# One-hot tiles five groups ahead of the sums, and six columns by TensorE in the first layer of a graph network

## The chip, the cores and the metric

The kernel runs on one core of one Trainium2 chip. The metric is the device time of one execution in microseconds (us), taken as the median of three runs. All names and line numbers below are those of the kernel before, unless the text says otherwise.

## The reference

Four graph layers run one after the other on 3125 nodes with 64 features and 103,125 edges that are sorted by their target node. Every layer fetches for each edge the features of its source node (`x[src]`), makes something of them, and reduces over the edges of each target. Between layers there is a normalization over the features.

```python
x = _layernorm(x + _L0_gnn_ref(x, edge_attr_64, ...))   # h_edge = (x[src] + bond) @ W, softmax per target, 2 heads
x = _layernorm(x + _L1_gnn_ref(x, edge_attr_3, ...))    # sum over 4 Gaussian weights of x[src]
x = _layernorm(x + _L2_gnn_ref(x, deg_isqrt, ...))      # maximum over x[src] * weight
x = _layernorm(x + _L3_gnn_ref(x, edge_index, ...))     # softmax per target, 1 head
```

## The kernel before

The edges are padded and laid out as 128 partitions with 810 columns each. The columns are worked on in 45 groups of 18 (`NG`, `G`). In each group the source features come by two ways. GpSimd gathers 13 columns in the first layer (layer 0) and 11 in layers 1 to 3 by one indirect DMA a column (`gather_group`, L521). The other columns, 5 in layer 0 and 7 later (`C`), come by TensorE: VectorE compares a row of quotients (source number divided by 5) with the node numbers and so makes five one-hot tiles (`hot_tile`, L1050); TensorE multiplies each with the features, split into three bf16 parts, 15 matmuls of 320 columns per edge column (`fetch`, L768); and VectorE picks one of the five features blocks of the result into the ring (`pick`: one copy, L1074, and four predicated copies, L1075).

The columns of a group are fetched in two parts (`PARTS`). In layers 1 to 3 part 0 has four columns in PSUM banks 0 to 3 and part 1 three columns in banks 4 to 6. In layer 0 part 0 has three columns in banks 0 to 2 and part 1 has two in banks 3 and 4. TensorE may write a part of group g only when VectorE has emptied that part of group g-1 (`filled`), and when the tiles of group g are there (`hot_ready`).

VectorE works in the order in which its program is written. One pass over group g is the sum (or the maximum) along the 18 columns: `sum_weighed` (L1191) in layers 0 and 3, `sum_rows` (L1284) in layer 1, `max_rows` (L1216) in layer 2. Between the steps of such a pass stands work for later groups (`fetch_steps`): after steps 1, 3, 5, 7 and 9 one tile each of group g+4, after steps 0, 2, 4, 6 and 8 the five picks of part 0 of group g+3, after steps 10 to 14 the five picks of part 1 of group g+3. The pass begins only when part 0 of group g+3 has been fetched. There is room for three groups of tiles (`HR`).

Layer 0 has more on TensorE. VectorE adds the edge features to the ring (`add_bond`, L1107); TensorE transposes the sum in nine blocks (`turn`, L784) into three PSUM banks, 7, 5 and 6; ScalarE copies each bank to SBUF (`copy_turned`, L630) between its two heads of weighted rows (L620); TensorE multiplies the copies with the attention vectors (`dots`, L796, into a corner of bank 7); and from these VectorE makes the logits of the next group (L1127 to L1139). TensorE goes through this in a fixed order: part 0 of group g+2, `turn` of group g+1, part 1 of group g+2, `dots` of group g+1.

SyncE loads the indices and the row of quotients (L374, L391) and stores the finished rows (L383). In layer 1 ScalarE makes three of the four weighted copies (L640).

Of the kernel before, what the change touches and what calls it, by code (L numbers as in the profile page):

```python
# [22 lines left out]
BF16 = mybir.dt.bfloat16  # L23
# [6 lines left out]
D = 64  # L30
P = 128
J = 810
EP = P * J
NP = 125
# [14 lines left out]
C = [5, 7, 7, 7]  # L49
# [32 lines left out]
def gnn(nc, x, src, src_t, dst, attr3, attr64, w0, attn_l, attn_r, gamma, beta,  # L82
        w1, mu, inv_sigma, bias1, w3, att_src, att_dst, bias3, out):
    with ExitStack() as ctx:
# [41 lines left out]
        def hot_shape(l):  # L126

            return (C[l], P + 2) if l == 0 else (1, C[l] * P)

        def hot_column(l, g, a, c):  # L130

            return hot(l, g)[:, a, c, 0:P] if l == 0 else hot(l, g)[:, a, 0, c * P:(c + 1) * P]

        def hot(l, g):

            rows, pitch = hot_shape(l)
            n = NT * rows * pitch // 2
            i = g % HR
            space, o = wz[:, :, :].rearrange("p a c -> p (a c)"), i * n
            if l and i == 2:  # L140
                space, o = before_loops if l == 1 else spare_big[:, :, :].rearrange("p a c -> p (a c)"), 0
            return space[0:NP, o:o + n].bitcast(BF16).rearrange("p (a c e) -> p a c e", a=NT, c=rows)
# [108 lines left out]
        def turn_ps(b):  # L251

            return ps[:, (7, 5, 6)[b], 0:6 * D]
# [116 lines left out]
        def _(sp):  # L370
# [79 lines left out]
            for l in range(4):  # L450
# [17 lines left out]
                load_srow(l, U)  # L468
                for g in range(NG):
                    if g + U < NG:  # L470
                        load_indices(l, g + U)
                    load_srow(l, g + U + 1)
# [247 lines left out]
        def _(pe):  # L720
# [30 lines left out]
            for l in range(4):  # L751
# [4 lines left out]
                def fetch(g, q):  # L756
# [3 lines left out]
                    if q == 0:  # L760
# [3 lines left out]
                    c0, c1 = PARTS[l][q]  # L764
                    for c in range(c0, c1):
# [6 lines left out]
                    last.then_inc(fetched[l][q], 1)  # L772

                def turn(g):
# [4 lines left out]
                    if g:  # L779
                        pe.wait_ge(turn_copied, g * 3)  # L780
                    for b in range(3):
                        for c in range(3):
                            j = 6 * b + 2 * c
                            last = nc.tensor.transpose(turn_ps(b)[:, c * P:(c + 1) * P],  # L784
                                                       ring[:, g % U, j:j + 2, :].rearrange("p j f -> p (j f)"),
                                                       ident[:, :])
                        last.then_inc(turned, 1)
# [12 lines left out]
                if l == 0:  # L800
# [3 lines left out]
                    turn(0)  # L804
# [772 lines left out]
```

## Time and profile before

| | |
|---|---|
| three runs | 3409.43, 3410.73, 3413.14 us; median 3410.73 |
| profiled execution | 3393.39 us, span of its instructions 3391.6 us |
| busy over the span | PE 82%, VectorE 74%, GpSimd 67%, ScalarE 40% |
| loop of layer 0, 181.1 to 863.2 us | PE 597.77 of 682.10 us, granted clock 0.91 |
| loop of layer 1, 1075.0 to 1710.6 us | PE 561.96 of 635.60 us, granted clock 0.98 |
| loop of layer 2, 1935.0 to 2495.8 us | PE 547.66 of 560.80 us, granted clock 1.00 |
| loop of layer 3, 2699.2 to 3261.2 us | PE 548.47 of 562.00 us, granted clock 1.00 |

The four loops are taken between starts of passes: from the pass over group 0 to that over group 41 in layer 0, from 1 to 39 in the others. A loop's length divided by its passes is its period. A row of the timeline gives start, length, engine, line, what is written and read, how many instructions were merged, and in brackets the idle time of the engine before and what ended it.

### The profile page before, as it was taken

To read this page: it belongs to the slowest core of one execution; us is meant where nothing else is said; L and a number is where in the kernel's file an instruction comes from. 1 tells how busy PE (TensorE), PEld (TensorE's weight loads), DVE (VectorE), ACT (ScalarE), POOL (GpSimd) and SP (SyncE) were. 2 spreads that over 40 slices of the span, in tenths; PEclk is the share of its full clock that TensorE was granted. 3 is DMA by queue.
4 is the path that set the end of the run, shared out by engine and by line. 5 is a ranking of instruction groups with operands and counts; after the bars stand their busy time and mean duration, and the time that the engine had idled before them with its cause. 6 is when DMAs were issued, how large, how long until landed. Compare 5 with 4: busy or idle time off the path is not lost.

```text
span 3391.6 us, 58388 instructions
## 1 busy us (share of the span) xinstructions
PE 2781.9 (82%) x19376; PEld 2018.1 (60%) x19376; DVE 2514.4 (74%) x8030; ACT 1363.4 (40%) x5553; POOL 2276.6 (67%) x2256
## 2 busy tenths in 40 slices
PE   2499888888539888888855999999982899999983
PEld 1377666666436666666635666666662566666763
DVE  6589888888666888877884466666675588888886
ACT  1267666666407787777771000000000133233332
POOL 6777777777437666666624777777756777777743
PEclk9999888999659999999985999999995999999995
DMA  8145444444213555555543233333331233333321
GB/s 218 38 129 166 143 141 138 147 136 141 92 41 90 183 190 175 182 173 172 181 175 89 57 79 79 84 84 76 82 90 29 61 80 87 85 78 86 86 66 41
DMA packets 169190, 379.02 MB, mean 112 GB/s; under 512 B 77699, under 2 KB 102515, under 8 KB 157238
## 3 DMA queue, kind: packets, MB, share of 16 engines
q1 hardware_dynamic: 87782, 290.46, 23.2%
q0 software_dynamic: 81104, 84.82, 14.1%
q8 instruction: 152, 2.49, 0.3%
q14 instruction: 152, 1.25, 0.1%
HBM read 155.32 MB, written 219.59 MB: 111 GB/s over the span
## 4 chain that ended last, share of the span: by engine, by line
PE 27%; DVE 17%; issue 7%; POOL 3%; DMA 1%; DVEq 0%; ACT 0%; SPq 0%; POOLq 0%
PE ps L768 27%; DVE ring_big L1075 4%; DVE rows_big L1191 3%; DVE rows_big L1216 2%; POOL rows_big L555 2%; DVE rows_big L1284 2%; DVE wz L1050 1%; DVE spare_big L1284 1%; POOL er_edges L532 1%; DVE spare_big L1050 1%; DVE ring_big L1074 0%; DMA xw<-quot_tab 0%; DMA rows_big<-run_tab,end_i 0%; PE ps L883 0%; DMA run_tab<-spare_big 0%
## 5 line engine op out<-in xcount | busy, mean ns | idle before, releaser
L521 POOL DMA_INDIRECT ring_big<-x_tab,idx x1485 | 1451.2, 977 | 652.2 <-issue 423.5
L768 PE MATMUL ps<-gauss,wz 125*128 125x320 bf16 x6300 | 871.9, 301 | 104.6 <-DVE wz L1050 103.6
L768 PEld LDWEIGHTS ps<-gauss,wz 125*128 125x128 bf16 x6300 | 613.9, 98 | 361.6 <-issue 81.8
L521 POOL DMA_INDIRECT ring_big<-in_x,idx x585 | 593.3, 1014 | 180.6 <-issue 178.0
L768 PE MATMUL ps<-spare_big,wz 125*128 125x320 bf16 x3375 | 516.1, 316 | 100.7 <-DVE wz L1050 100.7
L1075 DVE COPY_PREDICATED ring_big<-mask,ps 128x192 f32<-128x192 uint8 (+2 forms) x1440 | 548.1, 381 | 11.4 <-DVE rows_big L1191 0.6
L1191 DVE SCALAR_TENSOR_TENSOR rows_big<-rows_big,wexp 128x65 f32<-128x65 f32 x1860 | 467.0, 278 | 85.8 <-issue 74.1
L768 PE MATMUL ps<-er_mx,wz 125*128 125x320 bf16 x3150 | 444.8, 304 | 84.9 <-DVE wz L1050 84.9
L768 PEld LDWEIGHTS ps<-spare_big,wz 125*128 125x128 bf16 x3375 | 346.7, 104 | 251.7 <-issue 81.4
L620 ACT ACTIVATE rows_big<-ring_big,wexp 128x64 f32<-128x64 f32 x1890 | 462.3, 335 | 0.0
L768 PE MATMUL ps<-gauss,spare_big 125*128 125x320 bf16 x3150 | 436.8, 301 | 25.0 <-DVE ring_big L1075 16.0
L640 ACT ACTIVATE rows_big<-ring_big,gauss 128x64 f32<-128x64 f32 x1620 | 390.0, 333 | 130.7 <-DMA run_tab<-rows_big 100.5
L768 PEld LDWEIGHTS ps<-er_mx,wz 125*128 125x128 bf16 x3150 | 310.6, 99 | 218.8 <-DVE wz L1050 61.0
L768 PEld LDWEIGHTS ps<-gauss,spare_big 125*128 125x128 bf16 x3150 | 307.2, 98 | 154.1 <-DVE spare_big L1050 17.1
L1216 DVE SCALAR_TENSOR_TENSOR rows_big<-rows_big,neg,ring_big 128x64 f32<-128x64 f32 x810 | 224.0, 276 | 225.8 <-PE ps L768 220.1
L1050 DVE TENSOR_SCALAR wz<-xw,nid 125x896 bf16<-125x896 int16 (+1 forms) x675 | 344.8, 518 | 36.3 <-DMA xw<-quot_tab 36.3
L609 ACT ACTIVATE wexp<-wexp_in 128x72 f32<-128x72 f32 (+1 forms) x90 | 22.4, 248 | 723.5 <-DVE wexp_in L1139 723.5
L596 ACT COPY mask<-place 128x35 uint8<-128x35 uint8 (+1 forms) x180 | 36.9, 211 | 631.8 <-DVE ring_big L1075 590.2
L1284 DVE SCALAR_TENSOR_TENSOR rows_big<-rows_big,keep 128x256 f32<-128x256 f32 x525 | 250.5, 477 | 44.9 <-DVEq L1275 36.3
L555 POOL DMA_INDIRECT rows_big<-run_tab,end_i x100 | 128.0, 1280 | 205.9 <-DMA run_tab<-spare_big 100.1
L768 PE MATMUL ps<-er_mx,ring_big 125*128 125x320 bf16 x1575 | 223.9, 305 | 36.0 <-DVE ring_big L1050 25.4
L640 ACT ACTIVATE spare_big<-ring_big,gauss 128x64 f32<-128x64 f32 x810 | 195.0, 334 | 60.0 <-DMA run_tab<-spare_big 48.2
(261 smaller groups left out, 2293.9 us busy)
## 6 DMA issues: line engine op xcount, KB each, us to landing
run_tab<-rows_big SPq DMA_DIRECT2D x30, 2304.0 KB, 7.6
run_tab<-rows_big SPq DMA_DIRECT2D x30, 1188.0 KB, 4.4
run_tab<-spare_big SPq DMA_DIRECT2D x15, 2304.0 KB, 7.6
xw<-quot_tab SPq DMA_DIRECT2D x135, 218.8 KB
run_tab<-rows_big SPq DMA_DIRECT2D x45, 594.0 KB, 3.1
rows_big<-in_edge_attr SPq DMA_DIRECT2D x45, 576.0 KB, 4.2
run_tab<-rows_big SPq DMA_DIRECT2D x45, 576.0 KB, 5.8
ring_big<-x_tab,idx POOLq DMA_INDIRECT x1485
```

The costliest lines, as they stand in the source:

```text
L521: nc.gpsimd.indirect_dma_start(ring[:, s, j, 0:D], None, x_tab[l], bass.IndirectOffsetOnAxis(ap=idx[:, s, j:j + 1], axis=0)).then_inc(gath ...
L532: nc.gpsimd.indirect_dma_start(er_edges, bass.IndirectOffsetOnAxis(ap=put_i[:, k:k + 1], axis=0), er_n[:, k, :], None).then_inc(er_put, 16)
L555: nc.gpsimd.indirect_dma_start(ends[:, k * ROWW[l]:(k + 1) * ROWW[l]], None, run_tab[l], bass.IndirectOffsetOnAxis(ap=end_i[:, k:k + 1], a ...
L596: nc.scalar.copy(mask[:, g % U, :, 0:C[l]], place[:, :, g, CM - C[l]:CM]).then_inc(mask_ready[l], 1)
L620: ins = nc.scalar.activation(rows[:, j, h * 66:h * 66 + D], ring[:, s, j, :], ACT.Copy, scale=wexp[:, s, 0, h, j:j + 1])
L640: ins = nc.scalar.activation(rows[:, j, k * D:(k + 1) * D], ring[:, s, j, :], ACT.Copy, scale=gauss[:, k, g * G + j:g * G + j + 1])
L768: last = nc.tensor.matmul(ps[:, BANK0[l][q] + c - c0, 0:NB * D], hot_column(l, g, a, c), split(l)[:, t, a * NB:(a + 1) * NB, :].rearrange( ...
L1050: return v.tensor_scalar(hot(l, g)[:, a, :, 0:C[l] * P // rows], srow16(l, g).rearrange("n (c e) -> n c e", c=rows), nid5[:, a:a + 1], Non ...
L1075: return v.copy_predicated(to, mask[:, s, b, c0:c1].rearrange("p (c a) -> p c a", a=1) .broadcast_to([P, n, D]), of)
L1191: ins = v.scalar_tensor_tensor(rows[:, j, c0:c1], back[:, G - 1, c0:c1] if j == 0 else rows[:, j - 1, c0:c1], wexp[:, s, 1, h, j:j + 1], r ...
L1216: ins = v.scalar_tensor_tensor(rows[:, j, :], back[:, G - 1, :] if j == 0 else rows[:, j - 1, :], neg[:, g * G + j:g * G + j + 1], ring[:, ...
L1284: ins = v.scalar_tensor_tensor(rows[:, j, :], back[:, G - 1, :] if j == 0 else rows[:, j - 1, :], keep[:, g * G + j:g * G + j + 1], rows[: ...
```

## The change

1. In the passes the tiles of group g+5 are made where those of group g+4 were. The tiles of group 4 are made before the passes, after both parts of group 1 are picked. SyncE loads the row of quotients one group earlier.
2. In layer 0 TensorE fetches six columns, three in each part; part 1 has banks 3 to 5. GpSimd gathers 12 columns. A tile of layer 0 has three rows of 256 instead of five of 128, and is kept apart for each of the five node blocks; of every third group three tiles lie in `xt`.
3. The transposes of layer 0 use banks 7, 6 and 6. The third set waits until ScalarE has copied the second out of bank 6; it stands between the second and the third column of part 1.

```diff
-C = [5, 7, 7, 7]
+C = [6, 7, 7, 7]
...
-            return (C[l], P + 2) if l == 0 else (1, C[l] * P)
+            return (C[l] // 2, 2 * P + 2) if l == 0 else (1, C[l] * P)
...
+            if l == 0 and i == 2 and a >= 2:
+                space, o = xt[:, :, :].rearrange("p k f -> p (k f)"), (a - 2) * n
...
-            return ps[:, (7, 5, 6)[b], 0:6 * D]
+            return ps[:, (7, 6, 6)[b], 0:6 * D]
...
                 load_srow(l, U)
+                load_srow(l, U + 1)
                 for g in range(NG):
                     if g + U < NG:
                         load_indices(l, g + U)
-                    load_srow(l, g + U + 1)
+                    load_srow(l, g + U + 2)
                     store_rows(l, g)
...
-                    if g:
-                        pe.wait_ge(turn_copied, g * 3)
-                    for b in range(3):
-                        for c in range(3):
...
+                    if g or b == 2:
+                        pe.wait_ge(turn_copied, g * 3 + b // 2 * 2)
+                    for c in range(3):
...
                         fetch(g + 2, 0)
-                        turn(g + 1)
-                        fetch(g + 2, 1)
+                        turn(g + 1, 0)
+                        turn(g + 1, 1)
+                        fetch(g + 2, 1, (3, 5))
+                        turn(g + 1, 2)
+                        fetch(g + 2, 1, (5, 6))
                         dots(g + 1)
...
-                g3, g4 = LATE[l].get(g, g + 3), g + 4
+                g3, g5 = LATE[l].get(g, g + 3), g + 5
...
-                if hot_four:
-                    wait_hot(l, g4)
+                if hot_five:
+                    wait_hot(l, g5)
...
                 make_hot(l, 3)
-                for g in range(1, n):
+                fill(l, 1, 0)
+                fill(l, 1, 1)
+                make_hot(l, 4)
+                for g in range(2, n):
```

TensorE in the loop of layer 0, before: one iteration from part 0 of a group (three columns, 45 matmuls) over the transposes (L784) and part 1 (30) to the first of the dots (L796).

```order
L768 MATMUL ps<-spare_big,wz 128x320 [waits filled0,hot_ready0]
L768 MATMUL ps<-spare_big,wz 128x320 x44
L784 MATMUL ps<-ident,ring_big 128x128 [waits turn_copied,bond_added]
L784 MATMUL ps<-ident,ring_big 128x128 x8
L768 MATMUL ps<-spare_big,wz 128x320 [waits filled0]
L768 MATMUL ps<-spare_big,wz 128x320 x29
L796 MATMUL ps<-pair_vec,ring_big 128x4 [waits turn_copied]
```

The same iteration on TensorE with the change, where L774 is the fetch, L790 the transposes and L802 the dots.

```order
L774 MATMUL ps<-spare_big,wz 128x320 [waits filled0,hot_ready0]
L774 MATMUL ps<-spare_big,wz 128x320 x44
L790 MATMUL ps<-ident,ring_big 128x128 [waits turn_copied,bond_added]
L790 MATMUL ps<-ident,ring_big 128x128 x2
L790 MATMUL ps<-ident,ring_big 128x128 [waits turn_copied,bond_added]
L790 MATMUL ps<-ident,ring_big 128x128 x2
L774 MATMUL ps<-spare_big,wz 128x320 [waits filled0]
L774 MATMUL ps<-spare_big,wz 128x320 x29
L790 MATMUL ps<-ident,ring_big 128x128 [waits turn_copied,bond_added]
L790 MATMUL ps<-ident,ring_big 128x128 x2
L774 MATMUL ps<-spare_big,wz 128x320 x15
L802 MATMUL ps<-pair_vec,ring_big 128x4 [waits turn_copied]
```

Fifteen matmuls are new, and three of the nine transposes have moved in among the 45 matmuls of part 1, with a wait of their own.

VectorE at the start of layer 1, before: the picks of group 2, then the first pass, whose tiles (L1050) are those of group 4.

```order
L1074 COPY ring_big<-ps 128x256
L1075 COPY_PREDICATED ring_big<-mask,ps 128x256 x4
L1074 COPY ring_big<-ps 128x192
L1075 COPY_PREDICATED ring_big<-mask,ps 128x192 x4
L1266 COPY ps<-gauss 128x18
L1267 TENSOR_TENSOR rows_big<-ring_big,ps 128x18x64
L1284 SCALAR_TENSOR_TENSOR rows_big<-spare_big,keep,rows_big 128x256
L1074 COPY ring_big<-ps 128x256
L1284 SCALAR_TENSOR_TENSOR rows_big<-rows_big,keep 128x256
L1050 TENSOR_SCALAR wz<-xw,nid 125x896
```

The same place on VectorE with the change: L1060 is the tile, L1084 and L1085 the picks, L1297 the sum.

```order
L1060 TENSOR_SCALAR wz<-xw,nid 125x896 x5
L1084 COPY ring_big<-ps 128x256
L1085 COPY_PREDICATED ring_big<-mask,ps 128x256 x4
L1084 COPY ring_big<-ps 128x192
L1085 COPY_PREDICATED ring_big<-mask,ps 128x192 x4
L1279 COPY ps<-gauss 128x18
L1280 TENSOR_TENSOR rows_big<-ring_big,ps 128x18x64
L1297 SCALAR_TENSOR_TENSOR rows_big<-spare_big,keep,rows_big 128x256
L1084 COPY ring_big<-ps 128x256
L1297 SCALAR_TENSOR_TENSOR rows_big<-rows_big,keep 128x256
L1060 TENSOR_SCALAR ring_big<-xw,nid 125x896
```

The five tiles of group 4 now stand ahead of the picks of group 2, and the first pass writes the tiles of group 5 into the third place of the tile ring (`ring_big`); the pass itself has the same instructions in the same places.

## Rows read from the trace of the kernel before

**Rows 1.** Four stretches: length, busy time by engine, granted clock, DMA share, GB/s.
```profile
181.10:863.20 682.10, 597.77 (x4179) 449.45 (x4178) 586.46 (x2421) 432.61 (x1762) 523.62 (x521) 0.91 0.47 144
1075.00:1710.60 635.60, 561.96 (x3992) 392.37 (x3990) 518.53 (x1332) 498.25 (x2090) 428.06 (x421) 0.98 0.52 177
1935.00:2495.80 560.80, 547.66 (x3992) 387.02 (x3991) 348.44 (x1256) 8.02 (x36) 398.32 (x419) 1.00 0.32 81
2699.20:3261.20 562.00, 548.47 (x3992) 387.03 (x3991) 488.60 (x1559) 186.06 (x826) 417.22 (x438) 1.00 0.32 84
```

**Rows 2.** PE's waits in layer 1, 1075.0 to 1710.6: total, times, longest.
```profile
PE ps L768 <- DVE wz L1050: 48.3, 25, 2.2
PE ps L768 <- DVE ring_big L1050: 25.4, 13, 2.3
```

**Rows 3.** Timeline of layer 1, one pass (start, length, engine, line).
```profile
1288.88 0.48 DVE L1284 SCALAR_TENSOR_TENSOR spare_big<-rows_big,keep,spare_big 128x256 f32<-128x256 f32 x1 [2.61 <-DVEq L1275]
...
1295.22 0.43 DVE L1075 COPY_PREDICATED ring_big<-mask,ps 128x256 f32<-128x256 uint8 x1
...
1295.95 0.44 DVE L1050 TENSOR_SCALAR wz<-xw,nid 125x896 bf16<-125x896 int16 x1
...
1296.45 14.44 PE L768 MATMUL ps<-er_mx,wz 125*128 125x320 bf16 x105 [1.90 <-DVE wz L1050]
...
1301.26 1.35 DVE L1267 TENSOR_TENSOR rows_big<-ring_big,ps 128x1152 f32<-128x1152 f32 x1
...
1305.22 0.48 DVE L1284 SCALAR_TENSOR_TENSOR rows_big<-spare_big,keep,rows_big 128x256 f32<-128x256 f32 x1 [2.61 <-DVEq L1275]
```

**Rows 4.** Timeline of layer 3, one pass.
```profile
2929.41 0.43 DVE L1075 COPY_PREDICATED ring_big<-mask,ps 128x256 f32<-128x256 uint8 x1
...
2929.93 0.60 DVE L1050 TENSOR_SCALAR spare_big<-xw,nid 125x896 bf16<-125x896 int16 x1
...
2930.59 14.44 PE L768 MATMUL ps<-gauss,spare_big 125*128 125x320 bf16 x105 [0.58 <-DVE spare_big L1050]
```

**Rows 5.** PE's largest wait in layer 0, 181.1 to 863.2.
```profile
PE ps L784 <- DVE ring_big L1107: 65.0, 28, 4.5
```

**Rows 6.** VectorE groups, layer 0, 181 to 863: busy, mean ns, idle before, releasers.
```profile
L1050 DVE TENSOR_SCALAR wz<-xw,nid 125x640 bf16<-125x640 int16 x205 | 110.1, 537 | 0.0
...
L1075 DVE COPY_PREDICATED ring_big<-mask,ps 128x192 f32<-128x192 uint8 x164 | 59.4, 362 | 0.0
L1107 DVE TENSOR_TENSOR ring_big<-ring_big,rows_big 128x1152 f32<-128x1152 f32 x41 | 55.9, 1363 | 71.9 <-DMA ring_big<-in_x,idx 71.9
L1075 DVE COPY_PREDICATED ring_big<-mask,ps 128x128 f32<-128x128 uint8 x164 | 47.2, 288 | 0.1
```

**Rows 7.** GpSimd's gathers in the same stretch of layer 0.
```profile
L521 POOL DMA_INDIRECT ring_big<-in_x,idx x521 | 524.6, 1007 | 158.8 <-issue 158.8
```

**Rows 8.** Timeline of layer 0, one pass early in the layer.
```profile
256.38 4.40 ACT L620 ACTIVATE rows_big<-ring_big,wexp 128x64 f32<-128x64 f32 x18
...
256.93 0.48 DVE L1191 SCALAR_TENSOR_TENSOR spare_big<-rows_big,wexp,spare_big 128x65 f32<-128x65 f32 x2
...
257.05 1.21 PE L784 MATMUL ps<-ident,ring_big 128*128 128x128 f32 x9 [0.46 <-DVE ring_big L1107]
...
258.10 4.24 PE L768 MATMUL ps<-spare_big,wz 125*128 125x320 bf16 x30
...
260.69 1.20 ACT L630 COPY ring_big<-ps 128x384 f32<-128x384 f32 x3
...
262.17 2.07 PE L796 MATMUL ps<-pair_vec,ring_big 128*128 128x4 f32 x18
...
264.68 6.29 PE L768 MATMUL ps<-spare_big,wz 125*128 125x320 bf16 x45 [0.44 <-DVE wz L1050]
...
271.30 0.48 DVE L1191 SCALAR_TENSOR_TENSOR rows_big<-spare_big,wexp,rows_big 128x65 f32<-128x65 f32 x2
...
278.97 7.96 PE L768 MATMUL ps<-spare_big,wz 125*128 125x320 bf16 x45 [0.36 <-DVE wz L1050]
```

More of the change, by code:

```diff
@@ L754, in _, with fetch @@
                 pe.wait_ge(split_ready[l], 1)
-                def fetch(g, q):
+                def fetch(g, q, columns=None):
                     if g >= NG:
                         return
-                    if q == 0:
+                    c0, c1 = PARTS[l][q]
+                    first, end = columns or (c0, c1)
+                    if q == 0 and first == c0:
                         pe.wait_ge(hot_ready[l], g + 1)
-                    if g:
+                    if g and first == c0:
                         pe.wait_ge(filled[l], fills(g - 1, q))
-                    c0, c1 = PARTS[l][q]
-                    for c in range(c0, c1):
+                    for c in range(first, end):
                         for a in range(NT):
@@ L771, in fetch, with turn @@
                                     start=(a == 0 and t == 0), stop=(a == NT - 1 and t == 2))
-                    last.then_inc(fetched[l][q], 1)
-                def turn(g):
+                    if end == c1:
+                        last.then_inc(fetched[l][q], 1)
+                def turn(g, b):
                     if g >= NG:
@@ L778, in turn @@
                     pe.wait_ge(bond_added, g + 1)
-                    if g:
-                        pe.wait_ge(turn_copied, g * 3)
-                    for b in range(3):
-                        for c in range(3):
[L783 to L787, printed above, removed]
+                    if g or b == 2:
+                        pe.wait_ge(turn_copied, g * 3 + b // 2 * 2)
+                    for c in range(3):
+                        j = 6 * b + 2 * c
+                        last = nc.tensor.transpose(turn_ps(b)[:, c * P:(c + 1) * P],
+                                                   ring[:, g % U, j:j + 2, :].rearrange("p j f -> p (j f)"),
+                                                   ident[:, :])
+                    last.then_inc(turned, 1)
                 def dots(g):
@@ L803, in _ @@
                         fetch(g, 1)
-                    turn(0)
+                    for b in range(3):
+                        turn(0, b)
                     dots(0)
@@ L1049, in hot_tile @@
                 rows = hot_shape(l)[0]
-                return v.tensor_scalar(hot(l, g)[:, a, :, 0:C[l] * P // rows],
+                return v.tensor_scalar(hot(l, g, a)[:, :, 0:C[l] * P // rows],
                                        srow16(l, g).rearrange("n (c e) -> n c e", c=rows),
@@ L1142, in fetch_steps @@
             def fetch_steps(l, g):
[L1144 removed]
+                g3, g5 = LATE[l].get(g, g + 3), g + 5
                 fills_three = g3 is not None and g3 < NG
[L1146 removed]
+                hot_five = g5 < NG
                 picked = None
[L1149 to L1150 removed]
+                if hot_five:
+                    wait_hot(l, g5)
                 if fills_three:
@@ L1156, in at @@
                     nonlocal picked
-                    if j < 2 * NT and j % 2 and hot_four:
-                        ins = hot_tile(l, g4, j // 2)
+                    if j < 2 * NT and j % 2 and hot_five:
+                        ins = hot_tile(l, g5, j // 2)
                         if j // 2 == NT - 1:
```

15 lines of the change are left out of this document (8 added, 7 removed).

## The prediction

> **What bounds the kernel now.** I read the four loops first, by a table of stretches [rows 1], since the page's shares are means over stages with different limits. Divide each length by its passes: 682.10 / 41 = 16.64 us a pass in layer 0, 635.60 / 38 = 16.73 in layer 1, 560.80 / 38 = 14.76 in layer 2 and 562.00 / 38 = 14.79 in layer 3. The passes can be checked by the matmul counts of the same rows: 3992 / 105 = 38, and 4179 / (75 + 9 + 18) = 41. Together the loops are 2440 of the 3392 us, and the change touches nothing else but the few groups at either end of a loop.
>
> TensorE is nearly full in layers 2 and 3: what it is not busy is 560.80 - 547.66 = 13.1 us and 562.00 - 548.47 = 13.5 us, or 0.35 a pass. In layer 1 it is idle for 73.6 us, 1.94 a pass, and the waits say that all of it ends with a tile, L1050 [rows 2]. In layer 0 it is idle for 84.3 us, and the largest part is not the tiles but the addition of the edge features, L1107, 65.0 us [rows 5]; that addition itself waits 71.9 us for gathers [rows 6]. GpSimd in layer 0 waits for nobody: 1007 ns a gather and 158.8 us / 521 = 305 ns from one to the next [rows 7], so 13 gathers are 13 x 1.312 = 17.06 us. That is the bound of layer 0 in its later part. Early in the layer, while the ring of five groups is still ahead, VectorE goes from pass to pass without a wait in 271.30 - 256.93 = 14.37 us [rows 8].
>
> **Tiles a group earlier, layer 1.** The timeline shows a loop between two engines [rows 3]. The pass starts at 1288.88. Its last pick of part 0 ends at 1295.22 + 0.43 = 1295.65, 6.77 after the start, and its last tile at 1295.95 + 0.44 = 1296.39, 7.51 after. TensorE, free for 1.90 us, starts 0.06 later. Part 0 is 60 of 105 matmuls, 60 / 105 x 14.44 = 8.25 us, so it ends at 1304.70, and the next pass, which waits for it, starts 0.52 later at 1305.22. With the tiles there already, TensorE waits for the pick instead, which is 0.74 us earlier: the period becomes 6.77 + 0.06 + 8.25 + 0.52 = 15.60. This pass had 16.34; the mean of 16.73 is higher because the granted clock was 0.98, not 1.00 [rows 1], and a low stretch lengthens part 0. So the gain lies between 38 x 0.74 = 28 us, if the low stretches stay, and 38 x (16.73 - 15.60) = 43 us, if they go. TensorE's wait falls from 1.90 to 1.16 a pass; layers 2 and 3 with 0.35 have a clock of 1.00. I take 41, near the upper end, because layer 1 is low so rarely with 1.9 that a wait of little more than half of it should seldom do it. Others have room under 15.60: VectorE ends the pass and the next product at 1301.26 + 1.35 = 1302.61, 13.73 after the start; ScalarE is busy for 498.25 / 38 = 13.1; GpSimd needs (428.06 + 421 x 0.305) / 38 = 14.6. The new waits of the tiles find their condition met: the place for group g+5 was last read by the fetch of group g+2, and the pass begins after part 0 of g+3. What is late next is the pick, then GpSimd.
>
> **Layers 2 and 3.** In layer 3 [rows 4] the last pick of part 0 ends at 2929.84 and the last tile at 2930.53; TensorE begins at 2930.59 after 0.58 of waiting, so it was free at 2930.01, 0.17 after the pick. Without the tile it doesn't wait at all and the period is its work, 14.44. That gives 560.80 - 38 x 14.44 = 12 us and 562.00 - 38 x 14.44 = 13 us; with 0.17 of room a slow pick will now and then still be late, so I take 24 for both. The least is half, 12, if every second pass is late. GpSimd, (398.32 + 419 x 0.305) / 38 = 13.8 us in layer 2, and VectorE, 488.60 / 38 = 12.9 in layer 3, stay below.
>
> **Layer 0.** Three engines change.
>
> GpSimd loses 45 gathers: 12 x 1.312 = 15.74 a group.
>
> VectorE gets a wider tile and wider picks. A tile of 768 instead of 640 elements takes between 537 ns and 537 x 1.2 = 644 [rows 6]; I take 0.06 us more each, 0.3 a pass. Part 1 goes from two to three columns: four picks from 288 to 362 ns [rows 6] and the copy by as much, 0.37. So 14.37 + 0.67 = 15.04.
>
> TensorE gets 15 matmuls. Its work before is, from the transposes at 257.05 to the end of the dots at 262.17 + 2.07 = 264.24, 7.19 us, and 6.29 for the 45 of part 0 [rows 8]: 13.48. Fifteen more cost 15 / 45 x 6.29 = 2.10, the divided transposes perhaps 0.1 (an estimate: transposes and the change to the next matmul are 258.10 - 257.05 = 1.05 for nine). That is 15.68, and TensorE is the fullest but for GpSimd, which has its head start of some groups and so need not hold it up.
>
> The new wait, for the second copy out of bank 6, is covered: ScalarE's first head starts at 256.38 and takes 4.40, the three copies end at 260.69 + 1.20 = 261.89, the second at about 261.5. TensorE comes to the third set after two thirds of the transposes and 30 matmuls, 257.05 + 0.8 + 4.24 = 262.1 [rows 8]. That is 0.6 to spare. If that cover goes, the last 15 matmuls, the dots and with them the logits of the next group stand behind it, at 41 us a loop for each us of delay. The dots need the third copy only 2.1 us of matmuls later.
>
> So the period falls from 16.64 to 15.68 at the least; with two engines within 0.1 of each other and now and then a low clock I take 15.85, which is 41 x 0.79 = 32 us. Ends: 41 x 0.96 = 39, and nothing, if TensorE takes as long as the gathers did.
>
> The sixth tile column, the tiles of group 4 before the loop (five tiles, 2.7 us) and the longer first fetches stand at the start, where VectorE waits for TensorE or for gathers; I cost them at nothing, and at 2.7 us a layer if that is wrong.
>
> **The sum.** 41 + 24 + 32 = 97 us. The profiled execution took 3393.39 us (its span is 3391.6), so it would take 3296. The median of the runs shown is 3410.73, 17 us more, in time that this profile doesn't show; taken along unchanged, the forecast is 3410.7 - 97 = 3314 us.
>
> **The rivals.** *Layer 0 gives nothing or a little less than that.* TensorE becomes its bound, and the granted clock there is only 0.91 [rows 1]. At two levels, 1.2 and 2.4 GHz, 0.91 means 18% of the time at the lower one: 123 us, 3.0 a pass, of which half is lost, 1.5 a pass. Until now gathers hid that. If it stayed, the period would be 15.68 + 1.5 = 17.2, layer 0 would lose 23 us, and the time be 3410.7 - 65 + 23 = 3369; with a period of 16.64 it is 3346. For it: the dots, 2.07 us of each pass, stay, and low stretches have followed them [rows 8]. Against it: the low stretches came together with waits (84.3 us), and these nearly go; in rows 8 the 45 matmuls at 264.68 follow dots and a wait of 0.44 at full speed, the next ones at 278.97 after 0.36 don't. Chance 0.22.
>
> *The pick takes the place of the tile.* If the picks were themselves held up as long as the tiles were, layers 1 to 3 would give about 10 us and the time would be 3410.7 - 32 - 10 = 3369. For it: the two are only 0.7 apart. Against it: nothing but the tiles stands between them in the order, and VectorE does not wait inside part 0 of a pass [rows 3, 4]. Chance 0.07.
>
> *Slower.* Layer 0 falls into the lower clock more often than before: the dots and the third set with its own wait for ScalarE break up the fetch. One such stretch costs 7.96 - 6.29 = 1.67 us in a part 0 [rows 8]. Two in each pass make the period 15.68 + 3.34 = 19.0, 41 x 2.4 = 98 us more, and 3410.7 + 98 - 65 = 3444. It decides from 16.64 + 65 / 41 = 18.2 on, 1.5 stretches a pass, where 0.9 (1.5 us / 1.67) were there before. The Trainium skill, "TensorE: Matmul & The Clock Gate", section "A second HAM failure mode: psum-queue depth-cycling", speaks for this rival: it says that a kernel which cycles through PSUM banks and idles TensorE for moments between groups of matmuls can swing between the two levels and lose more by that than by the pauses. By that rule the new wait on bank 6 would cost more than its length; the trace so far has the lowest clock where TensorE's waits are most, and 1.00 in layers 2 and 3, which cycle through seven banks with waits of 0.35. Chance 0.05.
>
> **How the numbers follow.** Forecast 0.66, the three rivals 0.22, 0.07 and 0.05. The upper ends of all terms, 43 + 25 + 39 = 107, give 3304, and some 15 more are possible at the ends of the loops and in the 17 us not seen: 3288. The lower ends, 28 + 12 + 0 = 40, give 3371; I set 3364, which takes in most of the first two rivals. The measurement can tell a change of about 0.2% (7 us) from none. Faster is the forecast and nearly all of the first two rivals, 0.93; within 0.2% 0.02; slower 0.05.
>
> **What would show it.** Right: no wait of TensorE for a tile in the loops; the period of layer 1 at 15.6 with waits of about 1.2 that end with a pick, of layers 2 and 3 at 14.45 to 14.5; in layer 0 no wait of L1107 for gathers, TensorE busy nearly throughout, 15.7 to 16. Wrong: a granted clock in layer 0 still at 0.91, a wait of the third transposes for L630 on ScalarE, a wait for the quotients' load, or GpSimd again with no wait through all of layer 0.

## The result, and the profile after

The changed kernel takes 3267.42 us (median of four runs, 3263.98 to 3270.74) beside 3410.08 us of the kernel before (3407.87 to 3413.14): a ratio of 0.9581, interval 0.9564 to 0.9598. It is faster by 143 us, where 97 were forecast, and lies 21 us below the range. Its profiled execution took 3269.64 us (span 3267.8), against 3393.39 (3391.6) of the kernel before. All line numbers from here on are those of the changed kernel: fetch L774, transposes L790, dots L802, tile L1060, picks L1084 and L1085, `add_bond` L1117, gathers L526, `copy_turned` L635.

The four loops of the changed kernel, cut as in [rows 1] and with the same columns:

```profile
193.00:824.00 631.00, 628.54 (x4798) 480.63 (x4797) 608.58 (x2416) 430.10 (x1754) 470.36 (x480) 1.00 0.50 155
1031.50:1628.80 597.30, 548.04 (x3992) 387.66 (x3991) 519.87 (x1331) 496.89 (x2085) 436.42 (x423) 1.00 0.56 189
1851.70:2394.90 543.20, 542.84 (x3991) 389.87 (x3990) 340.87 (x1255) 8.01 (x36) 401.13 (x418) 1.00 0.32 84
2596.00:3138.70 542.70, 542.65 (x3992) 389.58 (x3991) 482.93 (x1560) 186.22 (x827) 411.61 (x430) 1.00 0.32 86
```

TensorE is busy nearly throughout in three of the four loops, and the granted clock is 1.00 in all; layer 0 had 0.91 and layer 1 0.98. The lengths give the periods: 631.00 / 41 = 15.39 us, 597.30 / 38 = 15.72, 543.20 / 38 = 14.29 and 542.70 / 38 = 14.28.

| part | before, us | after, us | difference | forecast |
|---|---|---|---|---|
| loop of layer 0 | 682.10 | 631.00 | -51.1 | -32 |
| loop of layer 1 | 635.60 | 597.30 | -38.3 | -41 |
| loops of layers 2 and 3 | 1122.80 | 1085.90 | -36.9 | -24 |
| start, up to the first pass | 181.1 | 193.0 | +11.9 | 0 |
| the rest of the span | 770.0 | 760.6 | -9.4 | 0 |
| span | 3391.6 | 3267.8 | -123.8 | -97 |
| median above the profiled execution | 16.7 | -2.2 | -18.9 | 0 |

The last two rows add up to the 142.7 us between the medians. The rest of the span is mostly the few passes at either end of a loop.

What TensorE waits for in the loops of layers 0, 1 and 2, one line each (total, times, longest; layer 3 has no such row), in place of [rows 2, 5]:

```profile
PE ps L790 <- DVE ring_big L1117: 1.6, 7, 0.3
PE ps L774 <- DVE ring_big L1085: 49.3, 38, 1.7
PE ps L774 <- DVE ring_big L1085: 0.2, 1, 0.2
```

No wait ends with a tile. Layer 1 waits 49.3 / 38 = 1.30 us a pass for a pick. One of its passes, the counterpart of [rows 3]:

```profile
1297.80 0.49 DVE L1297 SCALAR_TENSOR_TENSOR rows_big<-spare_big,keep,rows_big 128x256 f32<-128x256 f32 x1 [1.94 <-DVEq L1288]
...
1304.33 0.43 DVE L1085 COPY_PREDICATED ring_big<-mask,ps 128x256 f32<-128x256 uint8 x1
...
1304.90 13.34 PE L774 MATMUL ps<-er_mx,wz 125*128 125x320 bf16 x97 [1.44 <-DVE ring_big L1085]
1305.06 0.44 DVE L1060 TENSOR_SCALAR ring_big<-xw,nid 125x896 bf16<-125x896 int16 x1
...
1313.66 0.49 DVE L1297 SCALAR_TENSOR_TENSOR rows_big<-rows_big,keep 128x256 f32<-128x256 f32 x1 [1.94 <-DVEq L1288]
```

The last pick of part 0 ends at 1304.76, 6.96 after the start of the pass, TensorE begins 0.14 later while the tile is still to come, and the next pass starts 8.76 after that.

TensorE and ScalarE in one pass of layer 0 (two stretches, then ScalarE's copies), beside [rows 8]:

```profile
509.23 6.27 PE L774 MATMUL ps<-spare_big,wz 125*128 125x320 bf16 x45
515.52 0.87 PE L790 MATMUL ps<-ident,ring_big 128*128 128x128 f32 x6
516.23 2.07 PE L774 MATMUL ps<-spare_big,wz 125*128 125x320 bf16 x14
...
520.31 0.49 PE L790 MATMUL ps<-ident,ring_big 128*128 128x128 f32 x3
520.64 2.20 PE L774 MATMUL ps<-spare_big,wz 125*128 125x320 bf16 x15
522.68 2.07 PE L802 MATMUL ps<-pair_vec,ring_big 128*128 128x4 f32 x18
524.60 1.65 PE L774 MATMUL ps<-spare_big,wz 125*128 125x320 bf16 x11
```

```profile
519.16 0.83 ACT L635 COPY ring_big<-ps 128x384 f32<-128x384 f32 x2
520.84 0.48 ACT L635 COPY ring_big<-ps 128x384 f32<-128x384 f32 x1 [0.84 <-PE ps L790]
```

The second copy ends at 519.16 + 0.83 = 519.99, 0.32 before the third set of transposes starts at 520.31: the new wait is covered (by 0.24 at the least in the 41 passes of the loop). Three things about the rows matter below. The pass takes 524.60 - 509.23 = 15.37 us. A row of merged matmuls ends after the next row has begun: 515.52 + 0.87 = 516.39 against 516.23, 520.64 + 2.20 = 522.84 against 522.68, 0.16 each time. And in one place it does not: part 0 ends at 509.23 + 6.27 = 515.50, and the transposes begin only at 515.52. VectorE at that time:

```profile
514.11 1.35 DVE L1117 TENSOR_TENSOR ring_big<-ring_big,rows_big 128x1152 f32<-128x1152 f32 x1
515.83 0.48 DVE L1201 SCALAR_TENSOR_TENSOR rows_big<-spare_big,wexp,rows_big 128x65 f32<-128x65 f32 x2 [0.37 <-issue]
```

`add_bond` ends at 515.46, and the transposes, which wait for it, start 0.06 later. The next pass of VectorE, which waits for part 0, starts at 515.83, 0.33 after the end of that row. It is so in nearly all of the 41 passes (0.06 in 38, 0.33 in 39). So neither engine alone sets the pace of layer 0. From the start of a pass VectorE needs 15.04 us to the end of the next `add_bond`, then come 0.06, TensorE's 15.36 from the transposes to the end of the next part 0, and 0.33 (means of the loop): 30.79 us hold two passes, 15.39 each. TensorE loses about 0.2 us a pass by it. The list of waits shows only 1.6 us of that, because the end of the row before covers the rest.

GpSimd's gathers and VectorE's tiles in the loop of layer 0, beside [rows 6, 7]:

```profile
L526 POOL DMA_INDIRECT ring_big<-in_x,idx x480 | 470.4, 980 | 153.9 <-issue 145.1 <-DMA idx<-in_src 8.9
L1060 DVE TENSOR_SCALAR wz<-xw,nid 125x768 bf16<-125x768 int16 x158 | 95.7, 606 | 0.0
L1117 DVE TENSOR_TENSOR ring_big<-ring_big,rows_big 128x1152 f32<-128x1152 f32 x41 | 55.4, 1350 | 0.0
```

`add_bond` no longer waits for gathers, and GpSimd now waits a little for its indices. GpSimd is hardly less full than the others: 12 gathers take 12 x (0.980 + 145.1 / 480) = 15.4 us, as long as a pass. It holds nothing up, because the last gather of a group ends over 20 us ahead of its `add_bond`.

### The profile page after: what moved, and what is told of

It reads as the page before. It is cut to its first block, busy times and chain, and to the rows that moved or that the text cites. A ratio compares the mean times of both kernels' runs of the same rounds, so it can differ in the third digit from the quotient of the medians.

```text
span 3267.8 us, 59782 instructions
## 1 busy us (share of the span) xinstructions
PE 2793.4 (85%) x20051; PEld 2054.3 (63%) x20051; DVE 2531.3 (77%) x8030; ACT 1362.4 (42%) x5553; POOL 2226.3 (68%) x2211
## 4 chain that ended last, share of the span: by engine, by line
PE 71%; DVE 15%; POOL 5%; issue 4%; DMA 3%; ACT 1%; SPq 1%; DVEq 0%; POOLq 0%; ACTq 0%
PE ps L774 66%; DVE rows_big L1297 4%; POOL rows_big L560 3%; PE ps L802 3%; DVE ring_big L1085 2%; DVE spare_big L1297 2%; PE ps L790 2%; DMA rows_big<-dst_rows,bound_i 1%; POOL er_edges L537 1%; DVE rows_big L1201 1%; DMA xw<-quot_tab 1%; DVE wz L1060 1%; DMA rows_big<-run_tab,end_i 0%; SPq L422 0%; DMA run_tab<-spare_big 0%
## 5 line engine op out<-in xcount | busy, mean ns | idle before, releaser
L526 POOL DMA_INDIRECT ring_big<-x_tab,idx x1485 | 1461.8, 984 | 574.0 <-issue 435.6
L774 PE MATMUL ps<-gauss,wz 125*128 125x320 bf16 x6300 | 867.8, 300 | 86.1 <-DVE wz L1060 81.5
L774 PEld LDWEIGHTS ps<-gauss,wz 125*128 125x128 bf16 x6300 | 617.8, 98 | 332.1 <-issue 89.8
L526 POOL DMA_INDIRECT ring_big<-in_x,idx x540 | 533.6, 988 | 174.3 <-issue 163.0
L1085 DVE COPY_PREDICATED ring_big<-mask,ps 128x192 f32<-128x192 uint8 (+1 forms) x1440 | 565.6, 393 | 11.3 <-DVE rows_big L1226 0.5
L774 PE MATMUL ps<-spare_big,wz 125*128 125x320 bf16 x3240 | 472.1, 300 | 83.8 <-DVE wz L1060 83.8
L774 PE MATMUL ps<-er_mx,wz 125*128 125x320 bf16 x3150 | 434.0, 300 | 67.8 <-DVE ring_big L1085 35.3
L774 PE MATMUL ps<-gauss,spare_big 125*128 125x320 bf16 x3150 | 436.7, 301 | 14.4 <-DVE ring_big L1085 14.3
L774 PEld LDWEIGHTS ps<-spare_big,wz 125*128 125x128 bf16 x3240 | 318.4, 99 | 200.6 <-issue 83.8
L774 PEld LDWEIGHTS ps<-er_mx,wz 125*128 125x128 bf16 x3150 | 306.8, 98 | 194.7 <-issue 76.1
L774 PEld LDWEIGHTS ps<-gauss,spare_big 125*128 125x128 bf16 x3150 | 309.2, 98 | 137.8 <-issue 16.2
L1060 DVE TENSOR_SCALAR wz<-xw,nid 125x896 bf16<-125x896 int16 (+1 forms) x630 | 323.3, 522 | 36.0 <-DMA xw<-quot_tab 35.8
L601 ACT COPY mask<-place 128x35 uint8<-128x35 uint8 (+1 forms) x180 | 36.9, 211 | 616.3 <-DVE ring_big L1085 574.6
L1297 DVE SCALAR_TENSOR_TENSOR rows_big<-rows_big,keep 128x256 f32<-128x256 f32 x525 | 252.4, 481 | 29.1 <-DVEq L1288 25.1
L774 PE MATMUL ps<-er_mx,ring_big 125*128 125x320 bf16 x1575 | 219.2, 301 | 26.2 <-DVE ring_big L1085 26.2
```

The lines of the kernel that those rows point to most:

```text
L526: nc.gpsimd.indirect_dma_start(ring[:, s, j, 0:D], None, x_tab[l], bass.IndirectOffsetOnAxis(ap=idx[:, s, j:j + 1], axis=0)).then_inc(gath ...
L774: last = nc.tensor.matmul(ps[:, BANK0[l][q] + c - c0, 0:NB * D], hot_column(l, g, a, c), split(l)[:, t, a * NB:(a + 1) * NB, :].rearrange( ...
L1060: return v.tensor_scalar(hot(l, g, a)[:, :, 0:C[l] * P // rows], srow16(l, g).rearrange("n (c e) -> n c e", c=rows), nid5[:, a:a + 1], Non ...
L1085: return v.copy_predicated(to, mask[:, s, b, c0:c1].rearrange("p (c a) -> p c a", a=1) .broadcast_to([P, n, D]), of)
L1297: ins = v.scalar_tensor_tensor(rows[:, j, :], back[:, G - 1, :] if j == 0 else rows[:, j - 1, :], keep[:, g * G + j:g * G + j + 1], rows[: ...
```

## The experiments

**The kernel before as its own control.** No edit.

> The kernel before, unchanged, to find the 17 us by which its profiled execution (3393) lay below its timed runs (3408 to 3413). Theory A: that execution was lucky in layer 0, where gathers bound it; an execution at 3410 shows the 17 us in the loop of layer 0 (passes of 17.0 us instead of 16.64) and the other three loops within 3 us of 635.6, 560.8 and 562.0. Rival B: the 17 us are low stretches of TensorE's clock in layers 1 to 3; then layer 1 is at 645 us or more and layer 0 unchanged. Rival C: they lie outside the loops. The timed ratio against itself is 1.000 within 0.002 under all three.

It took 3409.21 us beside 3408.08, ratio 1.0006, interval 0.9992 to 1.002. Its trace, of an execution of 3409.74 us, has a span 16.3 us longer than the first profile: 6.9 more ahead of the first pass (6.5 of them ahead of the first tile, which starts at 127.52 instead of 121.05), 6.9 in the loop of layer 0, 6.2 in that of layer 1, and 3.7 less in the rest. So none of the three theories holds alone. In layer 0 it is the gathers, 1021 against 1007 ns [rows 7]:

```profile
L521 POOL DMA_INDIRECT ring_big<-in_x,idx x521 | 531.8, 1021 | 158.8 <-issue 158.8
```

521 x 14 ns = 7.3 us: where GpSimd is the bound, the loop is as long as its gathers are. In layer 1 TensorE's waits are as long as before (73.3 us and 73.6), but it is busy for 568.48 us instead of 561.96, at a granted clock of 0.97 instead of 0.98. So 13.1 of the 16.3 us lie in the two loops whose bounds the change takes away, and the 6.5 ahead of the first tile lie ahead of all that the change touches.

**The change again, and the last version, on one chip.** Two kernels, of which the second is built up below.

> The change itself once more, beside the last version on one chip, since the kernel before took 3408 us on one chip and 3396 on the next. If the 17 us that the prediction took along belong to the kernel before (it is the one that varies), the change takes 3260 to 3275 here whatever the kernel before takes. If they belong to the chip, it follows the kernel before: 0.958 of it, so 3253 beside 3396.

3266.95 us (3265.76 to 3267.57), beside 3394.76 of the kernel before (3384.81 to 3404.37); ratio 0.9625, interval 0.9605 to 0.9644. The kernel before is 15 us faster here than in the first comparison, the change takes the same. So most of the variation belongs to the kernel before.

**The tiles alone.** Part 1 of the change on the kernel before.

```diff
                 load_srow(l, U)
+                load_srow(l, U + 1)
...
-                g3, g4 = LATE[l].get(g, g + 3), g + 4
+                g3, g4 = LATE[l].get(g, g + 3), g + 5
...
-                for g in range(1, n):
+                fill(l, 1, 0)
+                fill(l, 1, 1)
+                make_hot(l, 4)
+                for g in range(2, n):
```

> The kernel before with the tiles made five groups ahead and nothing else: layer 0 still has five columns by TensorE, 13 gathers, three PSUM banks for the transposes. Theory: the two halves of the change are independent; layers 1 to 3 become those of the change (periods 15.7, 14.3, 14.3; 80 us less together), layer 0 stays bound by its gathers at 16.6 to 17 a pass with a granted clock near 0.91, so 3325 to 3335 us. Rival: the tiles also shorten layer 0, because TensorE's waits of 19 us for them and the low clock they bring go; then 3305 or less and a layer 0 clock near 1.00.

3314.38 us beside 3408.08, ratio 0.9726, interval 0.9699 to 0.9754: 94 us. Layers 1 to 3 have the periods of the change (15.71, 14.32, 14.28), layer 0 keeps 16.70 and a clock of 0.92. Every period is the expected one; the time is 11 us below the expected range.

**Six columns alone.** Parts 2 and 3 of the change, with the tiles of group g+4.

```diff
-C = [5, 7, 7, 7]
+C = [6, 7, 7, 7]
...
-            return ps[:, (7, 5, 6)[b], 0:6 * D]
+            return ps[:, (7, 6, 6)[b], 0:6 * D]
...
+                        turn(g + 1, 1)
+                        fetch(g + 2, 1, (3, 5))
+                        turn(g + 1, 2)
+                        fetch(g + 2, 1, (5, 6))
```

> The change without its first part: six columns and two PSUM banks in layer 0, tiles four groups ahead as before. Theory: in layer 0 TensorE comes to part 0 about 8.8 us after the start of a pass and the last tile is done after 7.95, so the tiles are no wait there; layer 0 is that of the change (15.4 a pass, clock 1.00, start about 9 us earlier since the tiles of group 4 are not made before the loop), layers 1 to 3 those of before: about 3410 - 62 + 3 = 3345 to 3360. Rival: layer 0 needs both parts, and with four groups ahead a pass takes over 16 us with TensorE waiting for tiles: 3375 or more.

3351.02 us beside 3408.08, ratio 0.9844, interval 0.9813 to 0.9875: 57 us. Layer 0 has 15.41 us a pass and a clock of 1.00, layers 1 to 3 are as before (16.87, 14.68, 14.80). So the halves are independent: the spans of the two, 3313.5 and 3346.9 us, lie 78.1 and 44.7 under that of the first profile, together 122.8, and the change lies 123.8 under it. By medians it is 94 + 57 = 151 against 143; the 14.7 us by which 3408.08 stands above the first profile are then counted twice. The clock of layer 0 comes back by the second half alone.

**The third transposes without their cover.** All nine transposes ahead of part 1, so that the wait for ScalarE's second copy has only part 0 in front of it.

```diff
                         turn(g + 1, 0)
                         turn(g + 1, 1)
-                        fetch(g + 2, 1, (3, 5))
                         turn(g + 1, 2)
-                        fetch(g + 2, 1, (5, 6))
+                        fetch(g + 2, 1)
```

> The change, but all three sets of transposes of layer 0 stand together ahead of part 1, so that the third, into the bank of the second, has to wait on the spot for ScalarE. Theory: the wait is covered in the change by the 30 matmuls between; without them TensorE stands from the end of the second set, about 0.9 us after the start of a pass, until ScalarE's second copy 4 us after it, some 3 us in each of 41 passes of layer 0; it is full there, so the passes go from 15.4 to about 18.5 and the time to about 3395. Rival: ScalarE's copies come earlier when TensorE is earlier, and the wait is under 1 us: 3310 or less.

3428.94 us in a single run, beside 3395.88: 33 us more than the kernel before, and layer 0 at 19.22 us a pass. TensorE, then its waits and the stretch of layer 0 (columns as in [rows 1]):

```profile
606.53 6.27 PE L774 MATMUL ps<-spare_big,wz 125*128 125x320 bf16 x45
612.64 0.82 PE L790 MATMUL ps<-ident,ring_big 128*128 128x128 f32 x6
616.31 0.52 PE L790 MATMUL ps<-ident,ring_big 128*128 128x128 f32 x3 [2.85 <-ACT ring_big L635]
```

```profile
PE ps L790 <- ACT ring_big L635: 116.1, 41, 3.2
```

```profile
200.00:980.00 780.00, 664.78 (x4745) 494.36 (x4744) 605.63 (x2386) 423.58 (x1729) 470.77 (x476) 0.94 0.38 124
```

116.1 / 41 = 2.83 us of wait a pass, and 19.22 - 15.39 - 2.83 = 1.0 more, which is the clock: 0.94 against 1.00. The expectation had the wait and not the clock. So the place of the third set, two thirds into part 1, is what keeps this wait at nothing; six columns with three banks were not run.

**Picks ahead of the tiles.** In the passes the five picks of part 0 come first, then the five tiles.

```diff
-                    if j < 2 * NT and j % 2 and hot_five:
-                        ins = hot_tile(l, g5, j // 2)
+                    if NB <= j < NB + NT and hot_five:
+                        ins = hot_tile(l, g5, j - NB)
...
-                    q, b = (0, j // 2) if j < 2 * NB else (1, j - 2 * NB)
+                    q, b = (0, j) if j < NB else (1, j - 2 * NB)
-                    if fills_three and b < NB and (q or j % 2 == 0):
+                    if fills_three and 0 <= b < NB:
```

> The change with the order inside a pass turned round: the five picks of part 0 after steps 0 to 4, the five tiles after steps 5 to 9. Theory: in layer 1 TensorE now waits 1.3 us a pass for the last pick of part 0; with the picks first that pick ends about 2 us earlier, TensorE no longer waits, and the bound becomes GpSimd with (436 + 129) / 38 = 14.9 us a pass: layer 1 loses 0.8 x 40 = 32 us, the other layers nothing, 3235 us. Rival 1: something else is just behind (the stores' landing before ScalarE, or VectorE), and layer 1 stays above 15.5: 3260 or more. Rival 2: picks on successive steps wait for each other and passes get longer in layers 2 and 3 too.

3271.36 us beside 3408.08, ratio 0.9600, interval 0.9573 to 0.9627: no gain on the change. The theory fell in layer 1, which takes 15.80 us a pass where 14.9 were expected; layer 3 fell to 14.23. GpSimd and VectorE in a pass of layer 1, and GpSimd's gathers over 1033 to 1631 us:

```profile
1307.30 0.45 DVE L1060 TENSOR_SCALAR wz<-xw,nid 125x896 bf16<-125x896 int16 x1
1307.66 0.48 DVE L1297 SCALAR_TENSOR_TENSOR rows_big<-rows_big,keep 128x256 f32<-128x256 f32 x1
1308.05 0.45 DVE L1060 TENSOR_SCALAR wz<-xw,nid 125x896 bf16<-125x896 int16 x1
1308.42 0.48 DVE L1297 SCALAR_TENSOR_TENSOR rows_big<-rows_big,keep 128x256 f32<-128x256 f32 x1
1308.50 3.49 POOL L526 DMA_INDIRECT ring_big<-x_tab,idx  x1 [0.30 <-issue]
...
1310.33 0.45 DVE L1060 TENSOR_SCALAR wz<-xw,nid 125x896 bf16<-125x896 int16 x1
...
1312.30 1.01 POOL L526 DMA_INDIRECT ring_big<-x_tab,idx  x1 [0.30 <-issue]
```

```profile
L526 POOL DMA_INDIRECT ring_big<-x_tab,idx x394 | 478.6, 1215 | 120.1 <-issue 120.1
```

The gather that starts among the five tiles takes 3.49 us and ends 1.21 after the last of them (1308.50 + 3.49 against 1310.33 + 0.45). Each of the 38 passes has one such gather, of 3.49 us in 19 and of 2.73 in the other 19, where it starts one tile later; it always ends 1.21 after the last tile. And GpSimd waits for nothing: 478.6 + 120.1 = 598.7 us, the whole stretch. It has become the bound. The Trainium skill, "SBUF — State Buffer", section "Who interferes with whom", says that VectorE in a two-port mode holds a pair of ports that it shares with GpSimd, which is then blocked. The long gather agrees with that, if the tiles run in such a mode; the next run changes the form of the tiles.

**The tiles of layer 1 in seven rows.** On the kernel above, the tile of layer 1 is written as seven rows of 128 with a gap, as layer 0 writes three of 256.

```diff
-            return (C[l] // 2, 2 * P + 2) if l == 0 else (1, C[l] * P)
+            return (C[l] // 2, 2 * P + 2) if l == 0 else (C[l], P + 2) if l == 1 else (1, C[l] * P)
```

> The picks first, as in the run before it, and in layer 1 a tile laid out as seven rows of 128 at a pitch of 130 instead of one run of 896 (as layer 0 has had it with its own sizes). Theory: with the picks first one gather per pass of layer 1 took 3.49 us, from the second to past the last of five tiles 0.76 us apart, because a tile of one run keeps GpSimd from writing its descriptors; in rows it doesn't, so no gather is over 1.3 us, the tiles take 0.6 to 0.7 us instead of 0.45, and TensorE with 14.33 is the bound: passes of 14.3 to 14.7, layer 1 some 45 us shorter than in the change, 3220 to 3230 us. Rival: it is not the form but the five tiles so close together; then the long gather stays, layer 1 stays at 15.7 a pass and the time at 3265 to 3275.

3236.96 us beside 3395.88, ratio 0.9529, interval 0.9506 to 0.9551. The stretch of layer 1, its gathers and its tiles:

```profile
1033.00:1600.00 567.00, 544.89 (x3971) 383.10 (x3969) 556.09 (x1319) 488.43 (x2051) 416.24 (x415) 1.00 0.59 199
```

```profile
L526 POOL DMA_INDIRECT ring_big<-x_tab,idx x415 | 416.6, 1004 | 151.1 <-issue 116.4 <-DMA idx<-in_src 34.7
L1060 DVE TENSOR_SCALAR wz<-xw,nid 125x896 bf16<-125x896 int16 x129 | 86.6, 671 | 0.0
```

The long gather is gone, 1004 ns in the mean and 1.28 us at the most: it came from the form of the tiles and not from how close they stand, for the pause between two of them is still 0.31 us. That a mode of VectorE is behind the form is not shown by itself. A tile takes 671 ns instead of the 458 that it takes in the changed kernel, so VectorE is now full (556.09 of 567.00), and the period is 15.04, above the 14.3 to 14.7 expected.

**The rows alone.** The same edit on the changed kernel, picks and tiles in turn as there.

> The change with the tiles of layer 1 in rows (seven of 128 at a pitch of 130) and the order inside a pass as in the change. Theory: in this order TensorE waits for the last pick of part 0, four tiles stand ahead of that pick, and each takes 0.15 to 0.2 us longer in rows: passes of layer 1 of 16.3 to 16.5 instead of 15.7, 25 to 30 us more than the change, 3293 to 3300, though the gathers get shorter (from 1034 to under 1000 ns). Rival: the gathers bound layer 1 in the change already, and shorter gathers bring it down: 3255 or less.

3324.92 us beside 3395.88, ratio 0.9789, interval 0.9766 to 0.9813: 58 us worse than the change. The loop of layer 1 and what TensorE waits for in it:

```profile
1060.00:1709.00 649.00, 566.21 (x3990) 394.93 (x3990) 563.80 (x1335) 498.15 (x2091) 410.71 (x417) 0.97 0.50 173
```

```profile
PE ps L774 <- DVE ring_big L1085: 82.3, 38, 2.5
```

The period is 649.00 / 38 = 17.08. Four tiles stand ahead of the last pick and take 672 ns instead of 458, which makes 15.72 + 4 x 0.214 = 16.58, a little over the expected 16.3 to 16.5. The rest, which the expectation left out, is the clock: TensorE is busy for 566.21 instead of 548.04 us, 0.48 a pass. The slower tile form pays only where the picks come first.

**Start of layer 0.** On the version with picks first and rows, the scan over the targets' terms (`expand_er`, L1043) is moved ahead of the last picks of group 1, and the tiles of group 4 behind the first `add_bond`.

```diff
                 fill(l, 1, 0)
+                if l == 0:
+                    expand_er(1, 2)
                 fill(l, 1, 1)
-                make_hot(l, 4)
+                if l:
+                    make_hot(l, 4)
...
                 add_bond(0)
+                make_hot(0, 4)
...
-            expand_er(1, 2)
```

> The same, and at the start of layer 0 the expansion of the node terms stands between the two parts of group 1's picks, and the tiles of group 4 are made while VectorE waits for the first dots. Theory: in the change the first pass of layer 0 begins 12 us later than before because 9 us of longer fetches, the five tiles and the expansion stand one after the other on VectorE ahead of it; 6.6 of these now lie in waits, so 6 to 7 us less than the run beside it. Rival: TensorE's longer first fetches alone set the start; then no difference.

3229.59 us beside 3395.88, ratio 0.9510, interval 0.9490 to 0.9530, and 7.4 less than the run without it. The same kernel beside the change on one chip:

> The last version again, beside the change on one chip. Theory: layer 1 loses 38 x (15.72 - 15.04) = 26 us and the start of layer 0 7 to 9, so it takes 33 to 35 us less than the change. Rival: part of the gain shown against another chip was the chip; then it takes 20 to 28 less.

3225.09 us (3224.20 to 3227.55), against 3266.95 of the change: 42 us less, more than expected. By the traces the loop of layer 1 is 25.0 us shorter, the start 9.6 (2.2 of them ahead of the first tile), and layers 2 and 3 with the passes at their ends 10.5, which the expectation left out; 1.8 are lost elsewhere. VectorE at the start of layer 0, with the change and then in this version:

```profile
153.86 2.69 DVE L1060 TENSOR_SCALAR wz<-xw,nid 125x768 bf16<-125x768 int16 x5
156.46 3.69 DVE L1043 TENSOR_TENSOR_SCAN er_mx<-keep,er_first,er_mx 128x810 f32<-128x810 f32 x2
160.22 0.06 DVE L1046 MEMSET er_mx<- 128x2 f32 x1
160.37 1.36 DVE L1117 TENSOR_TENSOR ring_big<-ring_big,rows_big 128x1152 f32<-128x1152 f32 x1
```

```profile
145.02 3.70 DVE L1043 TENSOR_TENSOR_SCAN er_mx<-keep,er_first,er_mx 128x810 f32<-128x810 f32 x2
...
149.08 0.36 DVE L1084 COPY ring_big<-ps 128x192 f32<-128x192 f32 x1 [0.23 <-PE ps L774]
...
151.23 1.35 DVE L1117 TENSOR_TENSOR ring_big<-ring_big,rows_big 128x1152 f32<-128x1152 f32 x1
152.50 2.69 DVE L1060 TENSOR_SCALAR wz<-xw,nid 125x768 bf16<-125x768 int16 x5
```

The first `add_bond`, which TensorE waits for, starts at 160.37 with the change and at 151.23 here, where the scan fills a time in which VectorE waited for TensorE. This version beats both kernels.

## Why the prediction was wrong in size

Most of the mechanism was right: the pick takes the tile's place in layer 1, layers 2 and 3 run at TensorE's own pace, GpSimd no longer bounds layer 0, and the new wait stays covered (0.32 us to spare where 0.6 were worked out). Two steps failed in the same direction: the 17 us of the kernel before that were "taken along unchanged", and TensorE's work, which was read from the lengths of its rows. A third, the start at nothing, failed the other way. The sum was 46 us too small, by these terms.

- **"Taken along unchanged", 19 us.** The 17 us by which the median stood above the profiled execution were kept for the kernel after; there the median lies 2 below it. The control has longer gathers in layer 0 and a lower clock in layer 1 of the kernel before. The change takes 3267 us in both comparisons, where the kernel before takes 3410 and 3395, and in the second its runs spread over 2 us where those of before spread over 20. So most of the 17 belongs to the kernel before, and in the control to the two loops whose bounds the change takes away. Which of them varies from run to run is open: with the tiles alone, where layer 0 keeps its gathers, four runs spread over 2.2 us; with six columns alone, where layer 1 keeps its tiles, over 11.6. That points to layer 1, but four runs each can't settle it. Part of the 17 may be chance: in the control 6.5 lie ahead of the first tile, which starts at 127.52 there and between 119 and 124 us in all other traces.
- **Layer 0, 19 us.** The period was put at 15.68 and then at 15.85; it is 15.39. The row of TensorE's work was read to the end of its last matmul. By starts, as the overlaps of 0.16 us demand, the parts of [rows 8] are 7.19 and 6.29 less 0.16 each, 13.16; with 15 / 45 x 6.13 = 2.04 that is 15.20. The overlap was there to see: 257.05 + 1.21 is 258.26, and the next row begins at 258.10. The divided transposes did not cost their 0.1: by starts they take 516.23 - 515.52 and 520.64 - 520.31, together 1.04, beside 1.05. The 0.2 from 15.20 to 15.39 is the wait for `add_bond`. The prediction took the fullest engine for the bound; its 15.04 for VectorE came true, and the two engines, which wait for each other in turn, take longer than either would alone. So errors partly cancelled here, and that 15.68 is no further off is partly luck. The allowance of 0.17 for low clock had no counterpart either.
- **Layers 2 and 3, 13 us.** The same error: "the period is its work, 14.44". The period is now 14.29, with TensorE busy throughout, and 38 x 0.15 x 2 = 11 us come from that; 1 more is the room left for late picks, which were never late (one wait of 0.2 us in both loops).
- **The start, -12 us.** "I cost them at nothing" was wrong, and so was its other end, 2.7 us a layer. The first fetches of group 0 and 1 have 45 matmuls where part 1 had 30, and behind them in VectorE's order stand the tiles of group 4, the scan and the first `add_bond`, all in one line. Counted from the first tile, the first pass begins 60.1 us later before, 62.1 with the tiles alone, 67.3 with six columns alone and 70.9 with both. Nothing hid the work, because VectorE's waits at the start lie ahead of it in its program. With the scan moved into one of them it is 63.4.
- **Layer 1, -3 us.** 15.72 against 15.60, with waits of 1.30 against 1.16. The last pick came 6.96 after the start of the pass shown, not 6.77.
- **The rest of the span, 9 us.** The passes at the ends of the loops were not in the sum; it had only named them among 15 us that were possible. The stretches between and behind the loops are 4.3, 1.5, 2.3 and 1.3 us shorter.

The upper end of the range had a flaw of its own: 3364 lies below the 3371 of the lower ends and below two rivals at 3369. The result lies beyond the other end.

The rivals did not come about. The clock of layer 0 rose from 0.91 to 1.00 as soon as the waits for gathers went, and with the six columns alone it did too. The pick did not take the tile's place as a wait of the same length. As for the slower case: the Trainium skill, "TensorE: Matmul & The Clock Gate", section "A second HAM failure mode: psum-queue depth-cycling", warned that cycling through PSUM banks with moments of idleness can swing the clock. The change cycles through the banks with almost no idleness and holds 1.00, so the rule does not bite; where the same transposes make TensorE wait 2.83 us a pass, the clock is 0.94. There the kernel is slower than before, as the rival has it, but 2.83 us a pass of that is the wait itself and 1.0 the clock, and the rival had priced the clock alone. What decides is the cover of 0.32 us.

## What to carry to other kernels

Measure the work of a pipelined engine from start to start, not by the length of a merged row. Where two engines hand work to each other, add up the chain from one to the other and back; the fuller one alone does not give the period. When a bound is taken away, do not carry over a variation that may belong to it. Work added to an engine's program at the start of a stage is hidden only if a wait stands behind it in that program; look there for what the next engine needs first. An order and a form may pay only together: picks first gave nothing, the tiles in rows lost 58 us, and both gained 30.

## What the runs showed of the hardware

- One gather in each pass of layer 1 took 3.49 or 2.73 us instead of about 1, when five tiles of one row of 896 stood 0.76 us apart on VectorE with a sum between each two; it ended 1.21 us after the last of them. With the same tiles as seven rows of 128, 671 against 453 ns each and 0.98 apart, none took over 1.28. Why it lasts over all tiles, and not just one, stays open.
- TensorE's waits and the granted clock of a loop: 38 waits of 1.30 us in the mean left it at 1.00 (layer 1 of the change). 38 of 1.94 gave 0.98 (layer 1 before), 17 of 2.18 gave 0.98 too (layer 1 with the picks first), 38 of 2.17 gave 0.97 (rows alone), and 41 of 2.83 gave 0.94 (layer 0 with the transposes together). But layer 0 before had 0.91 with 28 waits of 2.3 and 24 of 0.8. So in the main loops with longer waits had the lower clock, but the waits alone do not order them all, and this is a description and not a law.
- The row of a run of merged matmuls ended 0.16 us after the next row had begun, in the rows shown, where TensorE did not wait. A wait shorter than that leaves no idle time in the profile: layer 0 of the change lost about 0.2 us a pass so.
